# First keys and queries placed by selection matmuls, embedding gathers issued ahead of the large projection weights

## What was changed

Three things are moved.

1. Layout of the first keys and queries. The first half of the first head's keys and the two heads per row tile of the first queries are now placed in `k6` and `q6` as the second half of the keys was: by matmuls with 0/1 selection matrices, followed by one copy on ACT and one on DVE each. There are three such placements (0: keys, first half; 1: queries; 2: keys, second half), and unit 0 waits for them and for no DMA. What is placed this way is left out of the DRAM round trip; the rest of it (other key heads, other queries of part 0 and 1) still goes there, and unit 8 now waits for both key loads. Keys of the first half are computed and stored first.
2. Order of loads. Only the 128 columns of `wq` that the first queries need are loaded at once; the other 384 columns and `wv` are issued when gather 5 has landed (before: all of `wq` and `wv` when gather 1 had).
3. Order of work on the engines. The first queries are projected after key tiles 4 and 5 (before: after tiles 0 and 1), the sum of squares of the weights is taken later, the four parts are split after the last tile, the selection matrices are written by ACT, and low parts of later queries come ahead of the unit's maximum on DVE.

```diff
@@ -167,7 +167,7 @@
     S.row = sem("ids_row_in_psum")
-    S.proj_w = [sem(f"{n}_loaded") for n in ("wk", "wq", "wv")]
+    S.proj_w = [sem(f"{n}_loaded") for n in ("wk", "first_wq", "wv", "other_wq")]
     S.late = sem("later_weights_loaded")
@@ -202,9 +202,10 @@
     S.ones_ld = sem("max_scale_rows_loaded")
+    S.select_zero = sem("selection_zeroed")
     S.select = sem("selection_ready")
-    S.k_sel = sem("keys_selected")
-    S.k_place = sem("selected_keys_placed")
+    S.selected = sem("rows_selected")
+    S.placed = sem("selected_rows_placed")
     S.k_load = [sem("first_keys_loaded"), sem("other_keys_loaded")]
@@ -232,10 +233,11 @@
-QK_PARTS = [("q", 0, 0), ("q", 0, 1), ("k", 0, 0), ("k", 1, 0)] + \
+QK_PARTS = [("k", 0, 0), ("q", 0, 0), ("q", 0, 1), ("k", 1, 0)] + \
            [("q", m, half * HT + a) for half in range(QH) for m in range(QM) for a in range(HT) if (half, m) != (0, 0)]
-FIRST_KEYS, LAST_KEYS = 2, 3
+FIRST_KEYS, FIRST_QUERIES, LAST_KEYS = 0, (1, 2), 3
 FIRST_PARTS = 4
+WEIGHTS_AFTER, SQUARES_AFTER, SQUARES_AT = 5, 4, TB - 1
@@ -322,7 +324,7 @@
         k_parts = parts_region[:, q_size:q_size + k_size].rearrange("p (s t) -> p s t", s=2)
-        select = sb("select", [P, 2, P], F16)
+        select = sb("select", [P, 1 + TILE_HEADS, 2, P], F16)
         q6, k6 = M.q6, M.k6
@@ -340,7 +342,9 @@
         ps_t, ps_k = banks[:, 2:4, :], banks[:, 5:7, :]
-        ps_sel, ps_q, ps_ss = banks[:, 7, :], banks[:, 7, 0:HQ], ps_k[:, 1, 0:2]
+        ps_q, ps_ss = banks[:, 7, 0:HQ], banks[:, 4, 0:2]
+        ps_sel = [banks[:, bank, :] for bank in (2, 7, 3)]
         uses, use_at = score_uses()
@@ -367,10 +371,20 @@
             to = q_parts[:, :, n, a * P:(a + 1) * P]
-            return to, ps_q[:, a * P:(a + 1) * P] if i < FIRST_KEYS else beside_bank("query", i)
+            return to, ps_q[:, a * P:(a + 1) * P] if i in FIRST_QUERIES else beside_bank("query", i)
...
             return scale[:, 0:1] if QK_PARTS[i][0] == "q" else scale[:, 1:2]
+        def place(engine, x, n):
+            rows = slice(x * TILE_ROWS, x * TILE_ROWS + PART_ROWS)
+            engine.wait_ge(S.selected, n + 1)
+            src = ps_sel[n][rows, :]
+            to = k6[rows, 0, n // 2 * BANK:(n // 2 + 1) * BANK] if n % 2 == 0 else \
+                q6[rows, 0, 0:TILE_HEADS, :].rearrange("p n t -> p (n t)")
+            done = engine.activation(to, src, ACT.Copy) if x == 0 else engine.tensor_copy(to, src)
+            done.then_inc(S.placed, 1)
@@ -398,6 +412,7 @@
             sp.dma_start(wk, rows_of(A.wk)).then_inc(S.proj_w[0], 16)
+            sp.dma_start(wq[:, :, 0:P], rows_of(A.wq)[:, :, 0:P]).then_inc(S.proj_w[1], 16)
@@ -418,8 +433,8 @@
                     rows = slice(x * TILE_ROWS, x * TILE_ROWS + PART_ROWS)
-                    sp.dma_start(k6[rows, half:, half * BANK:(half + 1) * BANK],
-                                 A.k_dram[half, :, :, half:].rearrange("i d g t -> (i d) g t"),
+                    sp.dma_start(k6[rows, 1:, half * BANK:(half + 1) * BANK],
+                                 A.k_dram[half, :, :, 1:].rearrange("i d g t -> (i d) g t"),
                                  ).then_inc(S.k_load[half], 16)
@@ -446,21 +461,21 @@
-            sp.wait_ge(S.gather[1], 16)
-            sp.dma_start(wq[:], rows_of(A.wq)).then_inc(S.proj_w[1], 16)
+            sp.wait_ge(S.gather[WEIGHTS_AFTER], 16)
+            sp.dma_start(wq[:, :, P:], rows_of(A.wq)[:, :, P:]).then_inc(S.proj_w[3], 16)
             sp.dma_start(wv, rows_of(A.wv)).then_inc(S.proj_w[2], 16)
...
             scale_rows()
-            sp.wait_ge(S.qk_lo, FIRST_KEYS)
+            store_keys(0)
+            sp.wait_ge(S.qk_lo, max(FIRST_QUERIES) + 1)
             for n in range(3):
...
                 sp.dma_start(to, src).then_inc(S.q_st[0][0], 16)
-            store_keys(0)
+            load_keys(0)
             sp.wait_ge(S.q_st[0][0], 3 * 16)
...
                 to, src = load_queries(0, 0, x)
-                sp.dma_start(to, src).then_inc(S.q_load[0][0], 16)
-            load_keys(0)
+                sp.dma_start(to[:, TILE_HEADS * HQ:], src[:, :, TILE_HEADS * HQ:]).then_inc(S.q_load[0][0], 16)
             store_keys(1)
@@ -505,7 +520,7 @@
                                    ALU.mult).then_inc(S.p_rstd, 1)
-                if t == 4:
+                if t == TB - 1:
@@ -576,6 +591,7 @@
             link(dve.memset(max_parts[:], 0.0))
+            dve.memset(select[:], 0.0).then_inc(S.select_zero, 1)
             dve.wait_ge(S.ident, 1)
@@ -601,11 +617,6 @@
-            link(dve.memset(select[:], 0.0))
-            for i, part in enumerate((0, 1, 0)):
-                to = select[:, part, :].rearrange("p (x r) -> p x r", x=ROW_TILES)[:, :, i * HD:(i + 1) * HD]
-                dve.tensor_copy(to, M.ident[:, 0:HD].unsqueeze(1).broadcast_to([P, ROW_TILES, HD])).then_inc(S.select, 1)
             def embed(t):
@@ -638,7 +649,7 @@
                 parts, ps = part_of(i)
-                dve.wait_ge(S.qk_hi, max(i + 1, FIRST_KEYS))
+                dve.wait_ge(S.qk_hi, max(FIRST_QUERIES) + 1 if i in FIRST_QUERIES else i + 1)
                 dve.scalar_tensor_tensor(out=parts[:, 1], in0=ps,
@@ -649,15 +660,13 @@
                     statistics(t)
-                if t == 4:
-                    scale_ratio()
-                if t == 6:
-                    scales()
+            scale_ratio()
+            scales()
             for i in range(FIRST_PARTS):
                 low_part(i)
-            dve.wait_ge(S.k_sel, 1)
-            rows = slice(TILE_ROWS, TILE_ROWS + PART_ROWS)
-            dve.tensor_copy(k6[rows, 0, BANK:], ps_sel[rows, :]).then_inc(S.k_place, 1)
+                if i >= max(FIRST_QUERIES):
+                    place(dve, 1, i - max(FIRST_QUERIES))
+            place(dve, 1, 2)
@@ -698,13 +707,13 @@
                     normalise(s)
+                for kind, i in beside_at(k + LEAD - 1):
+                    if kind == "query":
+                        low_part(i)
                 if k + LEAD < len(unit_of):
...
                         max_rows(unit_of[k + LEAD][0])
-                for kind, i in beside_at(k + LEAD - 1):
-                    if kind == "query":
-                        low_part(i)
                 for w, c in weights_at(k, CLIP_STEPS):
@@ -736,8 +745,24 @@
+            def set_selection():
+                act.wait_ge(S.select_zero, 1)
+                act.wait_ge(S.ident, 1)
+                for n in range(1 + TILE_HEADS):
+                    for i, part in enumerate((0, 1, 0) if n == 0 else (0, 0, 1)):
+                        to = select[:, n, part, :].rearrange("p (x r) -> p x r", x=ROW_TILES)[:, :, i * HD:(i + 1) * HD]
+                        if n == 0:
+                            src = M.ident[:, 0:HD].unsqueeze(1).broadcast_to([P, ROW_TILES, HD])
+                        else:
+                            src = M.ident[:, (n - 1) * ROW_TILES * HD:n * ROW_TILES * HD].rearrange("p (x d) -> p x d",
+                                                                                                  x=ROW_TILES)
+                        act.activation(to, src, ACT.Copy).then_inc(S.select, 1)
             def square_weights(n, w):
                 act.wait_ge(S.proj_w[n], 16)
+                if n == 1:
+                    act.wait_ge(S.proj_w[3], 16)
                 junk = M.w1q[:].rearrange("p c n -> p (c n)")[:, n * INNER:n * INNER + DC * w.shape[2]]
@@ -756,7 +781,7 @@
                 parts, ps = part_of(i)
-                act.wait_ge(S.qk_ps, max(i + 1, FIRST_KEYS))
+                act.wait_ge(S.qk_ps, max(FIRST_QUERIES) + 1 if i in FIRST_QUERIES else i + 1)
                 if i == 0:
@@ -768,6 +793,7 @@
+            set_selection()
             square_weights(0, wk)
@@ -775,15 +801,14 @@
                     normalise_x(t + 2)
-                if t == 1:
+                if t == SQUARES_AFTER:
                     square_weights(1, wq[:])
-                if t == OT + 1:
-                    for i in range(LAST_KEYS):
-                        high_part(i)
-            high_part(LAST_KEYS)
-            act.wait_ge(S.k_sel, 1)
-            rows = slice(0, PART_ROWS)
-            act.activation(k6[rows, 0, BANK:], ps_sel[rows, :], ACT.Copy).then_inc(S.k_place, 1)
+            for i in range(FIRST_PARTS):
+                high_part(i)
+                if i >= max(FIRST_QUERIES):
+                    place(act, 0, i - max(FIRST_QUERIES))
+            place(act, 0, 2)
             def exponentials(k, x):
@@ -799,6 +824,8 @@
+            for kind, which in beside_at(-1):
+                copy_v(which)
             for k in range(-LEAD, STEPS + DRAIN):
@@ -806,7 +833,7 @@
                         exponentials(kt, x)
-                for kind, which in beside_at(k + LEAD - 1):
+                for kind, which in beside_at(k + LEAD):
                     (high_part if kind == "query" else copy_v)(which)
@@ -845,13 +872,14 @@
                 pe.wait_ge(S.one, 1)
+                pe.wait_ge(S.h0, 6)
```

(53 more changed lines are left out.)

## What the kernel has to compute

```python
W_eff = W.at[token_indices].add(delta)       # 64 trained rows added to a 32000 x 512 table
h = W_eff[x]                                 # x: 4 x 1024 ids
n = layernorm(h)
q = (n @ Wq)  -> 32 heads of 16;   k, v = (n @ Wk), (n @ Wv) -> 8 heads of 16, each shared by 4 query heads
h = h + softmax(q k^T / 4) v @ Wo
h = h + bitlinear(layernorm(gelu(silu(bitlinear(layernorm(h), w1)))), w2)     # ternary weights, 8-bit activations
```

## Baseline

| what | before |
| --- | --- |
| median of 3 timed runs | 389.79 us (388.38 to 392.32) |
| the profiled execution | 392.76 us, span of its slowest core (core 0) 390.4 us |
| spans of cores 0 to 7 in it | 390.4, 376.0, 383.2, 379.2, 382.5, 381.5, 381.2, 378.5 us |
| mean granted TensorE clock, cores 0 to 7 | 0.891, 0.918, 0.915, 0.910, 0.902, 0.911, 0.915, 0.914 |
| busy share of the span, core 0 | PE 79%, DVE 72%, ACT 62%, POOL 28% |
| first unit of line 963 starts on cores 0, 1, 2, 5 | 53.2, 48.0, 55.4, 53.4 us |
| PE, DVE, ACT busy in 40 to 60 us, core 0 | 10.4, 4.2, 2.2 us of 20 |
| granted clock in 40:50, 50:60, 60:70, 70:80, core 0 | 0.81, 0.50, 0.67, 1.00 of full speed |

### Its profile

How to read it: one execution, slowest core, us unless ns; L and a number is a source line. 1 busy time by engine, 2 the same in 40 slices (tenths; PEclk the granted TensorE clock), 3 DMA queues, 4 the chain that set the end, 5 groups by cost and what they waited for, 6 DMA issues and landing times.

```text
span 390.4 us, 6013 instructions; the slowest of 8 cores (376.0 to 390.4 us)
## 1 busy us (share of the span) xinstructions
PE 308.7 (79%) x2195; PEld 131.7 (34%) x2203; DVE 279.3 (72%) x407; ACT 242.4 (62%) x438; POOL 109.8 (28%) x153
## 2 busy tenths in 40 slices
PE   4667459949869988888898889889998883849575
PEld 3366336523313323223223222222333431343443
DVE  4515126946765897898798899987767547789992
ACT  3336101136765896697588899977846694749642
POOL 7716000001100001321320000014533059937870
PEclk9988855968986999899799999987999998769699
DMA  6940461022342210242241132241000000000001
GB/s 123 172 116 1 123 128 22 21 75 75 107 133 80 72 43 1 75 127 60 78 128 55 34 126 104 110 108 29 3 2 0 0 2 0 0 0 3 27 28 54
DMA packets 14961, 23.88 MB, mean 61 GB/s; under 512 B 3348, under 2 KB 9716, under 8 KB 14548
## 3 DMA queue, kind: packets, MB, share of 16 engines
q0 software_dynamic: 3728, 14.94, 13.4%
q1 hardware_dynamic: 11204, 8.56, 8.6%
HBM read 19.89 MB, written 3.54 MB: 60 GB/s over the span
## 4 chain that ended last, share of the span: by engine, by line
PE 39%; DVE 25%; DMA 13%; ACT 7%; issue 7%; POOL 5%; SPq 2%; ACTq 0%; DVEq 0%; POOLq 0%
DVE unit_max L668 11%; PE banks L963 10%; PE banks L995 10%; PE banks L874 5%; DMA wq_sb<-in_wq 3%; PE banks L979 3%; PE banks L1224 3%; DMA q<-q_dram 3%; ACT probs L792 3%; DMA k<-k_dram 2%; DMA q_dram<-w2q 2%; DVE max_parts L678 2%; PE banks L1488 2%; DVE f_ymx L1408 2%; PE banks L1480 1%
## 5 line engine op out<-in xcount | busy, mean ns | idle before, releaser
L668 DVE TENSOR_REDUCE unit_max<-banks 128x1 f32<-128x1024 f32 x128 | 151.5, 1218 | 49.9 <-PE banks L963 49.2
L792 ACT ACTIVATE probs<-banks 128x512 f32<-128x512 f32 x256 | 137.5, 602 | 57.2 <-PE banks L979 56.3
L963 PE MATMUL banks<-k,q 48*128 48x512 f16 x256 | 85.7, 419 | 18.7 <-DMA k<-k_dram 9.3
L979 PE MATMUL banks<-q,k 50*128 50x512 f16 x256 | 85.9, 408 | 16.5 <-DVE w2q L642 10.2
L995 PE MATMUL banks<-probs,v 128*32 128x256 f32 x1024 | 87.0, 414 | 2.8 <-ACT o L798 2.8
L995 PEld LDWEIGHTS banks<-probs,v 128*32 128x32 f32 x1024 | 21.0, 110 | 56.3 <-issue 28.6
L963 PEld LDWEIGHTS banks<-k,q 48*128 48x128 f16 x256 | 15.5, 96 | 65.2 <-issue 47.1
L547 POOL TENSOR_SCALAR work<-work,w_scale 128x1024 f32<-128x1024 f32 x16 | 18.6, 1162 | 51.3 <-DVE w_scale L727 27.8
L979 PEld LDWEIGHTS banks<-q,k 50*128 50x128 f16 x256 | 17.8, 95 | 35.1 <-ACT probs L792 14.4
L527 POOL DMA_DIRECT2D work<-in_w1t x8 | 4.4, 547 | 85.8 <-PE banks L979 85.8
L874 PE MATMUL banks<-x_own_t,wq_sb 128*128 128x128 f32 x128 | 23.0, 335 | 4.1 <-DMA wq_sb<-in_wq 2.8
(11 more groups left out here) (175 smaller groups left out, 426.6 us busy)
## 6 DMA issues: line engine op xcount, KB each, us to landing
work<-in_w1t POOLq DMA_DIRECT2D x8, 512.0 KB, 4.4
work<-in_w2t POOLq DMA_DIRECT2D x8, 512.0 KB, 4.8
q_dram<-w2q SPq DMA_DIRECT2D x24, 64.0 KB
q<-q_dram SPq DMA_DIRECT2D x16, 96.0 KB
wq_sb<-in_wq SPq DMA_DIRECT2D x1, 1024.0 KB, 12.6
wo_sb<-in_wo POOLq DMA_DIRECT2D x1, 1024.0 KB, 7.0
b_sb<-in_b POOLq DMA_DIRECT2D x1, 1024.0 KB, 4.9
ln_g_sb<-in_ln_g POOLq DMA_DIRECT2D x1, 1024.0 KB, 4.9
```

The costliest lines, as they stand in the source:

```text
L668: dve.tensor_reduce(unit_max[:, s % 2, c:c + 1], banks[:, bank:bank + 2, :], AXY, ALU.max).then_inc(S.s1_read, 1)
L792: act.activation(probs[:, k % SLOTS, x], score_bank(use_at["item", k, x]), ACT.Exp).then_inc(S.exp, 1)
L963: last = pe.matmul(banks[:, S1_BANKS[n % 2] + half, :], q6[rows, queries, g * TILE_HEADS + j, a * P:(a + 1) * P], k6[rows, g, half * BANK: ...
L979: pe.matmul(score_bank(use), k6[rows, g, kt * P:(kt + 1) * P], q6[rows, half, g * TILE_HEADS:(g + 1) * TILE_HEADS, :], start=True, stop=Tr ...
```

## Timing with the edit

Faster: a run takes 6.0% less time than it did.

The median recorded for the kernel, of four executions, is 372.56 us. Against the kernel before (389.27 us median) the ratio is 0.940, 95% interval 0.932 to 0.949, so the change is worth about 23 us. The profiled execution took 368.30 us and its slowest core, core 4, had a span of 366.3 us.

The account below looks back on a forecast made before the run. Waits for DMA ahead of the first attention unit were taken to bound the kernel. Gains of 7.5 + 8 + 2 = 17.5 us, less 2 for contention, gave 374 us, range 366 to 383 us in 8 of 10 cases.

Parts of the forecast that it names:

- the copies of x end at about 32 us: Ahead of unit 0: without TensorE's stop for wq, tile 7 is copied at about 32 us, not 39.5; 7.5 us won.
- from the last copy to unit 0: Splits, selections and copies, about 5.5 us, replace 13.6 us, mostly a DRAM store and load; 8 us won.
- the other keys' load may hold unit 8: Unit 8 comes sooner than the other keys' load chain; up to 5 us of such a wait is covered at unit 16.
- the first units win 2 us from the clock: First units ran at a granted clock of 0.50; with no idle stretch ahead they may win 2 us more.
- behind unit 0 the rest follows the start: Cores 1, 2 and 5 ended 328 us after their unit 0, core 0 337 us, so the rest follows the start.
- 2 us are taken off for contention between the cores' loads: Taken off the summed gain of 17.5 us: 2 us for contention between the eight cores' gathers and weights.
- The strongest way to no gain: ScalarE waits for late wq, keys' load holds unit 8, slowest core's clock drops: 391 us; within 1% 0.06, slower 0.03.

## Afterwards

### Why the prediction was right in direction and range, and what it missed

The main cause of the measured outcome is twofold. The first keys and queries no longer pass through DRAM before the first unit of attention: with that trip put back alone the kernel took 379.65 us instead of about 366. And the PSUM banks of later queries come free sooner, because ScalarE takes their high parts one step earlier and VectorE takes their low parts ahead of its 1.2 us maxima: with VectorE's order undone alone it took 377.12 us. The two do not add up exactly with the rest, because later waits for queries take over a part of either.

- Forecast: the copies of x end at about 32 us instead of 39.5, so 7.5 us are won. Right for core 0: 32.4 us (7.1 us). In the mean of eight cores it was 32.9 us instead of 38.8 (5.9 us). The cause named was right in the main. TensorE no longer stops for wq behind tile 0; with that stop put back, four cores started unit 0 at 45.6 to 47.4 us instead of 38 to 40. The gathers' earlier place, which the change also makes, did nothing: with the weights issued early again the kernel took 367.17 us. What the prediction did not name is that VectorE too was held by this load: in the kernel before it waited for the squares of the weights for 4.7 to 12.1 us on all eight cores, with the statistics of later tiles behind it, and on the three cores where TensorE did not stop for wq the last copy still ended 2 to 3 us later than after. No run separates this hold.
- Forecast: from the last copy to unit 0 it is 5.5 us instead of 13.6, so 8 us are won. Right: 38.6 - 32.4 = 6.2 us, so 7.4 us won. Unit 0 was put at 37.5 us and came at 38.6. With the trip put back unit 0 came 17.0 us behind the last copy in the mean, against 13.4 in the kernel before: there the first store was issued at 38.6 us, ahead of the last copy's end at 39.5 (core 0), and with the trip put back behind it.
- Forecast: the other keys' load may hold unit 8, and up to 5 us of that are covered by unit 16's wait. The wait came, 6.7 us on core 4 and 5.8 on core 0, and was mostly covered: the maximum of unit 16 ran at 68.9 us on core 0 against 84.9 before, 16.0 us sooner, for a start that was 14.6 us sooner.
- Forecast: the first units win 2 us from the clock. Not shown in the total. Units 0 to 7 ran at a granted clock of 1.00 instead of 0.50, but the stop at unit 8 brought 0.50 back for 56 to 66 us. With the earlier start kept and the order on both engines undone, TensorE was busy for 216.9 us inside attention, against 217.4 before, so the start alone gave 0.5 us.
- Forecast: behind unit 0 the rest follows the start. This is the step that failed. The kernel before needed 326 to 337 us from unit 0 to the end on its eight cores, the kernel after 321 to 328. The prediction read the chain only up to unit 16 and gave no price to the exchanged work on ScalarE and VectorE, though the diff shows it. In the kernel before, TensorE's scores waited 10.1 to 10.6 us for low parts, in 11 waits of at most 1.6 us; after, 1.2 us. These 9 us returned as other idle time, the stop at unit 8 and a longer wait for queries at unit 32 (core 0: 3.1 to 6.5 us). What stayed is the clock: TensorE spent 24.8 us of attention at the low level instead of 35.4, and the same matmuls took 210.0 us instead of 217.4. With the order on both engines undone they took 216.9 again, so the order brought this and not the start.
- Forecast: 2 us are taken off for contention between the cores' loads. No run shows such a loss.
- The strongest way to no gain was to be that ScalarE waits for the late part of wq, the keys' load holds unit 8, and the slowest core loses the rest. Only the second came. ScalarE squared wq at 26.7 us without a wait, and the slowest core stood nearer to the others than before.

The forecast was 374 us in a range of 366 to 383. The recorded median, 372.56 us, lies in it, but it is near the point by luck: the three lower executions, at 365.10, 366.31 and 368.30 us, lie around the lower end of the range, about 8 us below the point. The forecast counted 15.5 us, all from the start and the first units. The mean core won 13.0 us at the start and 6.4 us inside attention and lost 1.2 us behind it; the rest of the 23 us is the slowest core, which came nearer to the mean.

Two things stay open. One is how the order raises the clock: no run separates the short waits from the rest of the order, and the traces show only that the lower clock came where they stood. The other is the spread of the cores: the slowest core stood 8.8 us above the mean before and 2.9 us after. Before, it was core 0, whose unit 0 started 1.1 us later than the mean and whose attention took 7.9 us longer, 5.7 us of them as longer busy time of TensorE. No run isolates why.

### What to carry to other kernels

Price every hunk of a diff, also one that only exchanges two blocks on one engine: look up who waits for the later block and sum those waits over the whole span, since eleven waits of 1 us do not show in a chain read for one stretch. Work that frees a bank for the bottleneck engine goes ahead of longer work that frees nothing, on every engine that has a part in freeing it: here ScalarE's earlier step gave nothing with VectorE's order undone. Compare the busy time of the same matmuls too, and not only idle time: here 6.9 of the order's 9.9 us stood there, as a lower clock. When a wait is removed, look for the next wait on the same resource (here the other keys at unit 8, then the queries at unit 32), and split a large load where only its first slice is needed, rather than move it in the queue.

### What the runs showed of the hardware

- The clock after a stop: TensorE had run at a granted 1.00 from 40 to 50 us, stood still for 6.7 us, and was granted 0.50 from 56 to 66 us (kernel after, core 4). The two levels are 1.2 and 2.4 GHz. At 0.50 successive steps of attention were 1.98 us apart (170 to 176 us, core 1 of the kernel after with the order undone on ScalarE and VectorE), against 1.10 us at 1.00. The Trainium skill, "TensorE: Matmul & The Clock Gate", section "Wait — 56ns, not 53.3ns?", gives 426.7 ns from start to start of 512-column matmuls at the low level and 215.7 at the high one. The trace is near: 400 ns at 0.50 (171.86 to 172.26 us), 6% less than the page has, and 220 ns at 1.00 (173.77 to 173.99 us in the kernel after). Where they differ, the measured figure holds for this kernel.
- The clock with many short waits: with the order undone, core 1 was granted 0.98 from 160 to 170 us, while TensorE was busy for 7.71 of 10 us, and then 0.50 for 6 us; its longest wait in the first stretch was 1.58 us. In the kernel after it was busy for 9.21 and 8.80 us of the same two stretches of 10 us and was granted 1.00 in both.
- A small store behind a large load: the 8 KB store of the maxima took 1.93 us with no load of keys ahead of it (kernel before, core 0). Issued 1.1 us behind the other keys' load it took 5.9 us, from 50.43 us to the issue at 56.33 that waits for it (kernel after, core 4; 4.9 and 5.3 us on cores 0 and 1). The queries' move is issued behind it, so whatever delayed the store delayed that too. No run takes the load away to show that it is the cause.
